# Fetching the last message tile of every second reloaded iteration row by row from two other queues

**Trace summary.** How to read it: one execution, slowest core, us unless ns; L and a number is a source line. 1 busy time by engine, 2 the same in 40 slices (tenths; PEclk the granted TensorE clock), 3 DMA queues, 4 the chain that set the end, 5 groups by cost and what they waited for, 6 DMA issues and landing times.

```text
span 4085.6 us, 58075 instructions
## 1 busy us (share of the span) xinstructions
PE 2974.0 (73%) x9559; PEld 1969.2 (48%) x9559; DVE 1402.8 (34%) x2808; ACT 505.1 (12%) x942; POOL 2903.8 (71%) x3093
## 2 busy tenths in 40 slices
PE   8998677877788777767766666666666666666669
PEld 3444455555555544444444444444444444444447
DVE  6886222323223222222223333333333333333332
ACT  3333000101001000000011111111111111111110
POOL 1677777777777777777777777777777777777740
PEclk9999799999999878888888788888788878887889
DMA  6999444666655444444444343443443443434426
GB/s 195 330 327 329 126 146 146 185 194 187 197 170 179 141 136 140 131 140 140 127 128 117 114 117 114 117 116 115 117 116 115 116 117 114 117 114 117 116 81 181
DMA packets 281431, 615.68 MB, mean 151 GB/s; under 512 B 79643, under 2 KB 156165, under 8 KB 268806
## 3 DMA queue, kind: packets, MB, share of 16 engines
q0 software_dynamic: 147072, 401.80, 33.8%
q1 hardware_dynamic: 119042, 200.53, 14.2%
q10 hardware_dynamic: 14980, 10.48, 0.8%
HBM read 467.20 MB, written 145.35 MB: 150 GB/s over the span
## 4 chain that ended last, share of the span: by engine, by line
POOL 48%; issue 21%; PE 15%; DVE 9%; DMA 6%; ACT 0%; POOLq 0%; DVEq 0%; ACTq 0%; SPq 0%
POOL messages L681 47%; PE ps_sum L1647 7%; DMA messages<-table,rows_now 6%; PE ps_q L1551 4%; PE ps_q L1846 2%; DVE onehot L1150 2%; DVE onehot L1145 2%; DVE rows_now L1238 1%; DVE h_block L1316 1%; DVE stats L1038 0%; DVE xn L1053 0%; PE ps_q L1692 0%; DVE h_block L1322 0%; DVE carry L1324 0%; DVE newton L1044 0%
## 5 line engine op out<-in xcount | busy, mean ns | idle before, releaser
L681 POOL DMA_INDIRECT messages<-table,rows_now x2728 | 2582.6, 947 | 831.7 <-issue 805.8
L1647 PE MATMUL ps_sum<-messages,onehot 128*128 128x256 f32 x5984 | 1804.5, 457 | 934.5 <-DMA messages<-table,rows_now 889.6
L1647 PEld LDWEIGHTS ps_sum<-messages,onehot 128*128 128x128 f32 x5984 | 1301.1, 226 | 1418.7 <-DMA messages<-table,rows_now 1039.5
L1551 PE MATMUL ps_q<-w_rel,x_t 128*128 128x512 f32 x1568 | 692.9, 595 | 0.3 <-ACT x_t L824 0.3
L1316 DVE TENSOR_TENSOR h_block<-ps_sum,carry 128x256 f32<-128x256 f32 x98 | 41.6, 424 | 1250.4 <-PE ps_sum L1647 1219.4
L1551 PEld LDWEIGHTS ps_q<-w_rel,x_t 128*128 128x128 f32 x1568 | 296.5, 192 | 334.7 <-issue 319.6
L1239 DVE TENSOR_TENSOR onehot<-ps_tr,edge_col 128x2048 f32<-128x2048 f32 x196 | 448.9, 2291 | 0.0
L681 POOL DMA_INDIRECT messages<-table,edge_row x264 | 250.4, 949 | 179.4 <-DMA table<-table_out 82.4
L1066 DVE TENSOR_TENSOR table_out<-ps_q,bias 128x512 f32<-128x512 f32 x196 | 135.5, 691 | 386.5 <-PE ps_q L1551 383.1
L1322 DVE TENSOR_TENSOR h_block<-h_block,ps_sum 64x256 f32<-64x256 f32 x98 | 41.6, 425 | 628.4 <-PE ps_sum L1647 628.4
L844 ACT ACTIVATE table_out<-table_out 128x512 f32<-128x512 f32 x196 | 118.4, 626 | 491.8 <-DVE table_out L1066 275.8
(11 more groups left out here) (214 smaller groups left out, 1435.9 us busy)
## 6 DMA issues: line engine op xcount, KB each, us to landing
table<-table_out SPq DMA_DIRECT2D x96, 1024.0 KB, 4.9
carried<-table SPq DMA_DIRECT2D x3968, 1.0 KB
carried<-table ACTq DMA_DIRECT2D x3968, 1.0 KB
messages<-table,rows_now POOLq DMA_INDIRECT x2728
spilled_messages<-messages SPq DMA_DIRECT2D x44, 512.0 KB, 6.2
messages<-spilled_messages SPq DMA_DIRECT2D x176, 128.0 KB, 2.9
w_rel<-slice_weights_t SPq DMA_DIRECT2D x50, 256.0 KB, 3.7
slice_weights_t<-weights_t SPq DMA_DIRECT2D x49, 256.0 KB, 2.4
```

Of the source, the lines that this page charges most:

```text
L681: pool.indirect_dma_start(out=target, out_offset=None, in_=table, in_offset=bass.IndirectOffsetOnAxis(ap=rows, axis=0)).then_inc(semaphore ...
L1551: last = mm(ps_q[c][:, :], x_t[:, slot, k * P:(k + 1) * P], w_rel[:, k, c * bank:(c + 1) * bank], start=(k == 0), stop=(k == 1))
L1647: last = mm(ps_sum[h][:, 0:dim], onehot[:, h, t, :], source, start=(t == 0), stop=(t == tiles[-1]))
```

**Old kernel.**

| what | value |
|---|---|
| median of 3 runs | 4095.47 us (4094.83 to 4096.21) |
| the profiled execution | 4087.68 us, span 4085.6 us |
| PE (TensorE matmul) busy | 2974.0 us, 73% |
| POOL (GpSimd) busy | 2903.8 us, 71% |
| DVE (VectorE) busy | 1402.8 us, 34% |
| ACT (ScalarE) busy | 505.1 us, 12% |
| mean granted TensorE clock | 0.871 |
| chain that ended last | POOL 48%, issue 21%, PE 15%, DVE 9%, DMA 6% |

**Task.**

```python
x = x + gnn(layernorm(x))          # two layers
x = x + ffn(layernorm(x))          # slice attention
# one graph layer:
xt  = einsum('ni,rio->rno', h, W)              # a table: 8 rows for each node
msg = relu(xt[edge_type, src] + b)             # one table row for each edge
h   = segment_sum(msg, dst, num_segments=6250)
```

**Change tried.** The 22 iterations with reloaded quads (10 to 31) become 11 pairs. In the second iteration of each pair GpSimd gathers 23 tiles instead of 24. The last tile comes into slot 0 of `carried`: rows 0 to 31 are sent by SyncE ahead of the reloads of that iteration, rows 32 to 63 behind the store of the table block of the iteration before, rows 64 to 95 by ScalarE at the end of the iteration two before, rows 96 to 127 by ScalarE in the iteration before, ahead of its four `relu`. The 12 `load_kept` are spread over the pairs, one each, and one follows them. The loops of SyncE, GpSimd, ScalarE and TensorE over these iterations go by pairs.

```diff
+    light = (after_spilled - first_spilled) // 2
+    first_light = first_spilled + 1
...
-    carried1, carried2 = 2 * pairs1 + 1, 2 * pairs2 + 1
+    carried1, carried2 = light + 2 * pairs1 + 1, 2 * pairs2 + 1
...
-                def load_spilled(i, n):
+                def load_spilled(i, n, apart):
                     for h in range(HALVES):
-                        sp.wait_ge(s_used[h * half_quads], i + (n + 1))
+                        sp.wait_ge(s_used[h * half_quads], i * apart + (n + 1))
...
-                with sp.Fori(0, 1) as i:
-                    load_spilled(i, first_spilled)
-                    store_table(i + (staged - 1 + tab_blocks), i + (staged - 1), 0, table2)
-                with sp.Fori(0, 12) as i:
-                    load_spilled(i, first_spilled + 1)
-                    store_table(i + (staged + tab_blocks), i + staged, 0, table2)
-                    load_kept(i)
-                with sp.Fori(12, after_spilled - first_spilled - 1) as i:
-                    load_spilled(i, first_spilled + 1)
-                    store_table(i + (staged + tab_blocks), i + staged, 0, table2)
-                for n in range(after_spilled - 2, first_carried - 2):
+                def carry_beside_reloads(m, kept):
+                    load_spilled(m, first_spilled, 2)
+                    store_table(m * 2 + (staged - 1 + tab_blocks), m * 2 + (staged - 1), 0, table2)
+                    if kept:
+                        load_kept(m)
+                    fetch(0, m * 2 + first_light, 0, 0, row_batch)
+                    load_spilled(m, first_spilled + 1, 2)
+                    store_table(m * 2 + (staged + tab_blocks), m * 2 + staged, 0, table2)
+                    fetch(0, m * 2 + first_light, 0, row_batch)
+
+                with sp.Fori(0, light) as m:
+                    carry_beside_reloads(m, True)
+                with sp.Fori(light, 12) as m:
+                    load_kept(m)
+                for n in range(staged - 1 + 2 * light, first_carried - 2):
                     store_table(n + tab_blocks, n, 0, table2)
...
-                with pool.Fori(2, after_spilled) as i:
+                with pool.Fori(2, first_spilled) as i:
                     gather_iteration(table1, i, first_quad=1)
+                with pool.Fori(0, light) as m:
+                    gather_iteration(table1, m * 2 + first_spilled, first_quad=1)
+                    gather_iteration(table1, m * 2 + first_light, first_quad=1, carries=True)
...
-                with act.Fori(1, first_carried - 2) as k:
+                with act.Fori(1, first_light - 2) as k:
+                    end_table_block(k)
+                with act.Fori(0, light) as m:
+                    end_table_block(m * 2 + (first_light - 2), begin=0)
+                    end_table_block(m * 2 + (first_light - 1), finish=0)
+                for k in range(first_light - 2 + 2 * light, first_carried - 2):
                     end_table_block(k)
...
+                        if q == quads - 1 and beside:
+
+                            m, first, before = beside
+                            landed = m * (2 * 16 * QUAD - 16) + ((first + 1) * (16 * QUAD) - before * 16)
+                            if before:
+                                pe.wait_ge(s_carried_sp[0][0], (m + 1) * (16 * sp_rows))
+                                pe.wait_ge(s_carried_act[0][0], (m + 1) * (16 * (P - sp_rows)))
...
+                                carried[:, 0, :] if beside and beside[2] and h * TILES + t == slots - 1 else \
...
-                with pe.Fori(0, after_spilled - first_spilled) as k:
-                    sum_block(k + first_spilled, reloaded=k)
+                with pe.Fori(0, light) as m:
+                    for odd in range(2):
+                        sum_block(m * 2 + (first_spilled + odd), reloaded=m * 2 + odd,
+                                  beside=(m, first_spilled + odd, odd))
```

More of the change, by code:

```diff
@@ L561, in load_spilled @@
                             sp.dma_start(messages[:, h * TILES + t, :],
-                                         spill[bass.ds(i * (HALVES * QUAD) + at_tile, 1)].rearrange("a p d -> (a p) d")
+                                         spill[bass.ds(i * (apart * HALVES * QUAD) + at_tile, 1)].rearrange("a p d -> (a p) d")
                                          ).then_inc(s_reloaded[h], 16)
@@ L1613, in sum_half @@
             def sum_half(h, i, layer, tiles=range(TILES), ahead_of={}, staged_before=after_spilled - 1, early=None,
-                         carried_before=0, fetched=None, reloaded=None):
+                         carried_before=0, fetched=None, reloaded=None, beside=None):
                 pe.wait_ge(s_onehot[h], i + 1)
@@ L1629, in sum_half @@
                             short += staged_before * (16 * QUAD)
-                        if q == quads - 1 and fetched:
+                        if q == quads - 1 and beside:
[4 more added lines that the diff above has]
+                                pe.wait_ge(s_carried_act[0][0], (m + 1) * (16 * (P - sp_rows)))
+                        elif q == quads - 1 and fetched:
                             m, first, slot, uses = fetched
@@ L1715, in transpose_first_rows, with sum_block @@
                     transpose_block(h_block, k * 2 + (copies - 1), ps_x).then_inc(s_tr_first, 1)
-                def sum_block(k, tiles=range(TILES), early=None, carried_before=0, fetched=None, reloaded=None):
+                def sum_block(k, tiles=range(TILES), early=None, carried_before=0, fetched=None, reloaded=None,
+                              beside=None):
                     sum_half(0, k, 0, early=early, reloaded=reloaded)
                     sum_half(1, k, 0, tiles, {1: lambda: transpose_first_rows(k), 2: lambda: end_table_block(k)},
-                             early=early, carried_before=carried_before, fetched=fetched, reloaded=reloaded)
+                             early=early, carried_before=carried_before, fetched=fetched, reloaded=reloaded,
+                             beside=beside)
                     pe.wait_ge(s_h, k * 2 + 1)
@@ L1728, in _ @@
                     sum_block(k + (FREE_STAGED + 1), early=lambda h, t: staged_at(res_slots, KEPT_STAGED, k, h, t))
-                with pe.Fori(0, after_spilled - first_spilled) as k:
-                    sum_block(k + first_spilled, reloaded=k)
-                sum_block(after_spilled)
-                sum_block(first_carried, fetched=(0, first_carried, 0, 1))
+                with pe.Fori(0, light) as m:
+                    for odd in range(2):
+                        sum_block(m * 2 + (first_spilled + odd), reloaded=m * 2 + odd,
+                                  beside=(m, first_spilled + odd, odd))
+                sum_block(after_spilled, carried_before=light)
+                sum_block(first_carried, carried_before=light, fetched=(0, first_carried, 0, 1 + light))
                 with pe.Fori(0, pairs1) as m:
                     for ahead in range(1, 3):
-                        sum_block(m * 2 + (first_carried + ahead), carried_before=ahead,
-                                  fetched=(m, first_carried + ahead, ahead % 2, ahead))
+                        sum_block(m * 2 + (first_carried + ahead), carried_before=light + ahead,
+                                  fetched=(m, first_carried + ahead, ahead % 2, ahead + (0 if ahead % 2 else light)))
                 sum_block(iters - 1, last_tiles, carried_before=carried1)
```

**Forecast.** The prediction took GpSimd alone to set the pace where the change acts, at 1.25 us a gather. From 4095.47 us it took 11 x 1.25 = 13.75 us, giving 4082 us, with a range of 4077 to 4092 us.

**Outcome.** The kernel needs nearly the same time, 0.36% less.

The changed kernel takes 4081.06 us (median of 7 runs, 4068.56 to 4081.24) beside 4094.83 us for the kernel before (7 runs, 4092.39 to 4096.21). By the medians it is 13.8 us faster. The ratio over the runs of both is 0.9964, 95% interval 0.9955 to 0.9973, which is 11 to 18 us.

The account below looks back on a forecast made before the run.

Parts of the forecast that it names:

- one product: Iterations with reloads, GpSimd: 11 gathers taken out of its chain at 1.25 us each, 13.75 us saved.
- the later iterations: Iterations already carrying a tile as rows: GpSimd keeps nearly the same pitch, 64 gathers in 78.00 us, not slowed by rows.
- idle time of SyncE and ScalarE: Stage with reloads: SyncE waited 337.1 us for TensorE and 227.4 us for ScalarE, 564 us of 690.
- 28.73 us for 64 rows: SyncE's time to send its 64 rows of a tile, 316 us for the 11 tiles.
- The order of events: Stage with reloads: ScalarE's rows delay relu and store; SyncE's second batch and next reloads follow, landing some microseconds before use.
- ScalarE's delay of the relu: Stage with reloads: ScalarE's share of the rows delays the four relu and with them the store; no size given.
- That TensorE would catch up: Iterations with reloads: if reloads land late, TensorE has about 7 us to spare in an iteration to catch up.
- The way to the other side: ScalarE's rows and SyncE's second batch delay reloads; pair 62 us instead of 60, total 4117 us; slower by over 0.2%: 0.11.
- The later stages kept the gain: Stages after the reloads: GpSimd paces them too, so the gain should reach the end; no separate size given.

**Why the prediction was right.**

It gave 4082 us by one product: 11 gathers taken from GpSimd, times 1.25 us. The measured time is 4081.06 us.

**The cause: 11 gathers fewer on the engine that sets the pace.** In the iterations with reloaded tiles GpSimd sends one gather every 1.2503 us and never waits longer than 0.3 us, before the change and after it. The stage took 660.14 us for 528 gathers and 646.42 us for 517, so 13.72 us went, and 11 x 1.2503 is 13.75. With the rows still sent and only the 11 gathers put back, the kernel took 4086.42 us beside 4086.47 for the kernel before in the same series of runs (ratio 1.0004, interval 0.9994 to 1.0013). So nothing else in the change, neither the loops by pairs nor the spread loads, brought a gain beyond the noise. One reading of the prediction was off, though not its conclusion: it put the later iterations at 64 gathers in 78.00 us, which would be 1.22 us each, but that count takes in gathers which the ends of the stretch cut. Over 434 gathers of these iterations the pitch was 1.2502 us.

**The rows cost no time.** The prediction held that 128 rows in every second iteration ride along in idle time of SyncE and ScalarE. With the gathers taken out and no row sent at all, the stage took 646.43 us, against 646.42 with the rows. The Trainium skill, on the page "DMA: Bandwidth & Descriptors", section "SWDGE vs HWDGE vs iDMA", says that descriptors for GpSimd's DMAs are computed by software on GpSimd's cores, and those for SyncE and ScalarE by hardware. No run here shows who computes a descriptor; what the traces show is that 128 single rows in each pair left the pitch of the gathers at 1.2503 us.

**What of SyncE's time the rows take was estimated too low.** The prediction took 28.73 us for 64 rows, from the later stage. In a pair of the changed kernel they occupy SyncE from 1021.23 to 1040.07 us and from 1056.90 to 1074.69, 36.6 us, because ahead of each batch of 32 its row numbers are loaded into registers (5.4 and 4.4 us in this pair). This did no harm, since 12.0 us of each 59.0 us pair were still idle.

**The order of events was as foretold.** ScalarE's second batch held back the four relu, the store came behind them, and behind the store SyncE's second batch and the next reloads. The reloads were still nearly in time: TensorE waited for them three times in the stage, 1.5 us in all, and for ScalarE's copy eight times, 18.6 us in all. The prediction had named ScalarE's delay of the relu and not that of this copy, which its first batch of rows holds back.

**That TensorE would catch up was wrong, and the short stage hid it.** The prediction gave TensorE about 7 us to spare in an iteration, to catch up if reloads were late. It was busy for 47.60 us of a 59.00 us stretch, which leaves 5.7 us for an iteration, and with its waits it did not catch up. The time by which VectorE's list of rows, copied behind TensorE's sums, was ready ahead of GpSimd's need fell from 8.24 us in the first pair to 1.55 us in the last. Without the rows it stayed above 9 us, and with the rows and all 24 gathers above 7.6. The stage ended before GpSimd had to wait. At some 0.6 us lost in each pair, two or three more pairs would have used up the rest; that is an estimate from these margins, and no run shows it. That the rows were free in all eleven pairs is in this respect luck.

**The way to the other side was real but not reached.** It said that rows, store and reloads follow each other until the reloads come late and the pairs stretch. With 64 more rows from SyncE in each pair just that happened: a pair took 85.1 us instead of 59.0, the stage 252.8 us more, TensorE waited 328.3 us for reloads, and GpSimd idled up to 26.9 us at a time. Of the addition 7.8 us in a pair went into SyncE's idle time, the rest lengthened the pair.

**The later stages kept the gain**, as the prediction said. GpSimd's last wait for the second table ended 13.98 us earlier than before.

**What to carry to other kernels.**

Where one engine sends at a fixed pitch and never waits, the worth of taking a piece off it is the pitch times the number of pieces. What has to be shown is that the queues which take the work over finish within the same period, with their own gaps (register loads, waits for a store) counted. A pacing engine without waits is not proof of that: follow, from period to period, how long before its use the last thing it needs is ready. Time the stage itself between two instructions of the pacing engine: whole executions of the same kernel here differed by up to 12.7 us (4068.56 to 4081.24).

**What the runs showed that I had not expected.**

The chain that ended last names the rows, although they cost no time. The page of the changed kernel:

```profile
POOL 41%; issue 20%; PE 18%; DVE 9%; DMA 6%; ACTq 3%; SPq 1%; ACT 1%; POOLq 0%; DVEq 0%
```

GpSimd fell from 48% to 41% and ScalarE's queue rose from 0% to 3%, some 120 us. Yet without any row the stage was as long to 0.01 us. Followed back from the end, the chain passes through TensorE, ScalarE's rows and GpSimd by whichever came last at each step, and where two paths are nearly equally long its shares say little about what removing one of them would bring. That the two were nearly equal is what the margin of 1.55 us shows as well. With the rows sent and all the gathers put back the chain names ScalarE's and SyncE's queues with 0%.

The end of the kernel varies from execution to execution: from the last gather to the output stage's first matmul it took 59.7 us at a mean granted clock of 0.74 in one trace and 56.1 us at 0.82 in another, with the same code. And two series of runs of the same kernel differed by 8.4 us (4094.83 and 4086.47 us by the medians).
